# Another order of an attention's operations over five engines, an inverse root as a power on GpSimd, and a function table loaded earlier

## The chip, the cores and the metric

One Trainium2 chip, all 8 NeuronCores. The cores run the same program on different data and do not talk to each other. The time is device microseconds of the slowest core.

## What is computed

A small network over 16 samples, 2 per core, each of 192 tokens of width 64. The first 64 tokens come from an image (wavelet maps, resized and projected), the other 128 are text. Then four residual blocks follow, each after a layer norm: an attention without weights, a feed-forward network for the half of the tokens that a router picks, an attention with 16 query heads and one key and value head, and a mixture of 32 experts. The change lies in the third block:

```
q = h @ wq.T;  k, v = halves of h @ wkv.T          # 16 heads of q, one of k and v, width 64
q = rmsnorm(rope(q)) * q_norm_w;  k = rmsnorm(rope(k)) * k_norm_w
scores = q @ k.T / sqrt(64), only keys at most 128 tokens back and none ahead
out = softmax(scores) @ v;  h = h + concat_heads(out) @ wo.T
rmsnorm(x) = x * rsqrt(mean(x * x) + eps)
```

## The kernel before

The kernel is one straight program. Every engine (SP for DMAs, GpSimd, VectorE, ScalarE, TensorE) has its own list of calls, written out by hand, and runs it in that order; between engines there are only semaphores. An instruction whose semaphore isn't there yet holds all that stands behind it on its engine. So the order of the calls (lines 355 to 360, 551 to 561, 767 to 778 and 1076 to 1091) is the schedule.

A core's 384 rows (2 samples of 192 tokens) are three tiles of 128: tile 0 and tile 1 hold the first 128 tokens of a sample each, tile 2 the last 64 of both. They are worked in the order `ORDER = (0, 2, 1)`, and t0, t1, t2 are the three in this order. Their 16 query heads are worked in halves of eight, k = 0 and 1. For each tile:

- TensorE projects the queries (`queries_projected`, L916), each weight split in two parts. ScalarE squares them (`squares`, L689): for a half that VectorE sums (`query_squares`, L500) in one pass, otherwise in eight passes that add up as they go (L698). The table `SUMMED_BY` (L66) says which.
- VectorE multiplies by cosine and sine (`query_rope`, L485, twice a half, from PSUM). GpSimd adds the two with neighbours swapped (`rotate`, L324).
- ScalarE takes the root of the mean square (`roots`, L705), VectorE its reciprocal (`inverses`, L509). VectorE or GpSimd multiplies the heads by it (`scale`, L515 and L350, by `SCALED_BY`, L67). For the keys: `keys_rotated`, `keys_scaled`, `keys_low` on GpSimd, `key_squares`, `keys_root`, `keys_rounded`, `keys_turned` on ScalarE, `key_rope`, `key_squares`, `key_inverses` on VectorE.
- TensorE transposes the heads (`queries_transposed`, L941). ScalarE copies them out in a rounded form (`high`, L712), VectorE takes what the rounding lost (`low`, L520).
- TensorE makes rough scores in the two S banks (`scores`, L953; two units for tile t0 and t2, four for t1), and VectorE takes the negative row maximum of each (`row_max`, L524). A unit can't start before the maxima of the one before have left the banks.
- TensorE transposes a tile's maxima (`maxima_transposed`), ScalarE copies them (`maxima`, L739), and two small DMAs on SP write them as a row of a matmul operand (`m_rows`, L280).
- TensorE makes the exact transposed scores less the maximum (`exponents`, L987, four steps of eight matmuls for one group; the fourth needs the row that the DMA wrote). ScalarE takes the exponential (`probabilities`, L743).
- TensorE multiplies by the values (`contexts`, L1015, three groups a tile in two banks in turn), which with a column of ones gives the sum too. The sum's reciprocal is VectorE's (`reciprocals`, L532). The division is ScalarE's for tile t0, head by head (L726 to L737), and VectorE's for the others (`normalised`, L538), by `DIVIDED_BY` (L68).
- TensorE transposes the result (`contexts_transposed`, L1044), ScalarE copies it (`contexts`, L760), TensorE projects it (`projected`, L1058).

`warm(n, bank)` (L807) issues n matmuls of ones, 512 columns wide, that nobody reads. All matmuls go through `mm` (L805) and all transposes through L824, so these lines stand in the profile for many places; ScalarE's copies are all L627. After the last projection come the residual sum, the layer norm, and the experts (`residual`, `normed`, `picked` from L564 on), first for tiles t0 and t1 together, then for t2.

ScalarE's functions need a table: Sqrt (with Square and Copy) up to L771, Exp from L772 on, Sqrt again from L777. A first small activation of each loads it at a chosen place.

Of the kernel before, what the change touches and what calls it, by code (L numbers as in the profile page):

```python
# [5 lines left out]
ALU = mybir.AluOpType  # L6
# [9 lines left out]
P = 128  # L16
NB = 16
PAIR = NB // CORES
D = 64
# [5 lines left out]
NH = 16  # L25
# [5 lines left out]
RMS_EPS = 1.1920929e-07  # L31
# [35 lines left out]
SCALED_BY = [("dve", "dve"), ("dve", "pool"), ("pool", "pool")]  # L67
DIVIDED_BY = ("act", "dve", "dve")  # L68
# [15 lines left out]
def early_fusion(nc, first, shapes, masks, weights, wqkv, txt, out):  # L84
    with ExitStack() as ctx:
        def sb(name, shape, dt=F32):
            return ctx.enter_context(nc.sbuf_tensor(name, shape, dt))
# [33 lines left out]
        ln_eps, zeros = sb("ln_eps", [P, 1]), sb("zeros", [P, NH])  # L121
# [55 lines left out]
        qc = signals("q_pe", "rope_dve", "sq_act", "ssq_dve", "root_act", "root_dve", "rot_pool", "m_pool", "m_dve", "tq_pe",  # L177
# [120 lines left out]
        def _(gp):  # L298
            gp.memset(ln_eps[:, :], LN_EPS)
            gp.memset(rms_eps[:, :], RMS_EPS)  # L300
            gp.memset(xa[:, :, :], 1.0)
# [47 lines left out]

            def scale(t, k):  # L350
                gp.wait_ge(qc["rot_pool"], nth(t, k))
                gp.wait_ge(qc["root_dve"], place[t] + 1)
                gp.tensor_tensor(*scale_operands(t, k), ALU.mult).then_inc(qc["m_pool"], 1)
# [4 lines left out]
            keys_rotated(), rotate(t0, 0), keys_scaled(), rotate(t0, 1), keys_low()  # L358
            rotate(t1, 0), rotate(t1, 1), scale(t1, 1), rotate(t2, 0), rotate(t2, 1)
# [3 lines left out]
        def _(ve):  # L363
# [174 lines left out]
            def normalised(t, n):  # L538
                v = 3 * place[t] + n
# [12 lines left out]
            key_rope(), roped(t0, 0), key_squares(), query_squares(t0, 0), query_rope(t0, 1, 0)  # L552
            key_inverses(), inverses(t0), query_rope(t0, 1, 1), scale(t0, 0), roped(t1, 0), scale(t0, 1)
            query_squares(t1, 0), query_squares(t1, 1), roped(t1, 1), inverses(t1), scale(t1, 0)
            row_max(t0, 0), low(t0, 0), low(t0, 1), row_max(t0, 1), low(t1, 0), roped(t2, 0)
            row_max(t1, 0), low(t1, 1), inverses(t2), row_max(t1, 1), roped(t2, 1), row_max(t1, 2)
            row_max(t1, 3), low(t2, 0), low(t2, 1), reciprocals(t0, 0), reciprocals(t0, 1), reciprocals(t0, 2)
            row_max(t2, 0), row_max(t2, 1)
            for t in (t1, t2):
                for n in range(3):  # L560
                    reciprocals(t, n), normalised(t, n)
# [63 lines left out]
        def _(ac):  # L625
# [142 lines left out]
            squares(t0, 0), key_squares(), squares(t0, 1), keys_root(), roots(t0), squares(t1, 0)  # L768
            keys_rounded(), squares(t1, 1), keys_turned(kh, 0, "kh_pe", "kh_act"), high(t0, 0), values()
            high(t0, 1), keys_turned(kl, 1, "kl_pe", "kl_act"), roots(t1), high(t1, 0), maxima(t0), squares(t2, 0), high(t1, 1)  # L770
            squares(t2, 1), roots(t2)  # L771
            ac.activation(scrap[:, 2:3], zeros[:, 2:3], ACT.Exp)  # L772
            probabilities(t0, 0), probabilities(t0, 1), high(t2, 0), maxima(t1), high(t2, 1)
            normalised(t0, 0), probabilities(t1, 0), normalised(t0, 1), normalised(t0, 2)
            contexts(t0, 0), probabilities(t1, 1), contexts(t0, 1), maxima(t2), probabilities(t1, 2)
            probabilities(t2, 0), contexts(t1, 0), probabilities(t2, 1), contexts(t1, 1)
# [26 lines left out]
        def _(pe):  # L803
# [112 lines left out]
            def queries_projected(t):  # L916

                for k in range(2):
                    if place[t] == 2:
                        pe.wait_ge(qc["lo_dve"], k + 1)  # L920
                    dst = bank[B_Q[t, k]][:, :]
                    mm(dst, xsT[:, P * t:P * t + P], w_hi[:, 512 * k:512 * k + 512], True, False)
                    mm(dst, xsT[:, P * t:P * t + P], w_lo[:, 512 * k:512 * k + 512], False, True).then_inc(qc["q_pe"], 1)
# [153 lines left out]
            queries_projected(t0), queries_projected(t1)  # L1077
            warm(11, B_XS), keys_transposed(0), warm(2, B_TQ[0]), queries_transposed(t0, 0), warm(4, B_TQ[1])
            scores(t0, 0, last=False), queries_transposed(t0, 1), warm(2, B_XS), keys_transposed(1)
            scores(t0, 0, first=False), scores(t0, 1), warm(3, B_XS)  # L1080
            queries_transposed(t1, 0), queries_projected(t2), maxima_transposed(t0)
            scores(t1, 0), queries_transposed(t1, 1)
            scores(t1, 1), scores(t1, 2), exponents(t0, 0), scores(t1, 3), exponents(t0, 1)
            queries_transposed(t2, 0), contexts(t0, 0)
            maxima_transposed(t1), queries_transposed(t2, 1), contexts(t0, 1), contexts(t0, 2), scores(t2, 0)
            exponents(t1, 0), contexts_transposed(t0, 0), scores(t2, 1), exponents(t1, 1)
            contexts_transposed(t0, 1), maxima_transposed(t2), exponents(t1, 2), projected(t0)
            contexts(t1, 0), contexts(t1, 1), exponents(t2, 0), contexts(t1, 2), exponents(t2, 1)
# [182 lines left out]
```

## Time and profile before

| | us |
|---|---|
| median of 3 runs | 107.73 (107.47 to 108.61) |
| the profiled execution, slowest core | 107.47 |
| its span, first to last instruction, core 3 | 105.7 |
| spans of the eight cores | 103.0 to 105.7 |
| busy: PE, PEld, DVE, ACT, POOL | 84.1, 56.9, 53.1, 48.2, 21.7 |

The profile is of one execution, on the slowest of its cores. PE is TensorE's matmuls, PEld its weight loads, DVE VectorE, ACT ScalarE, POOL GpSimd. Times are microseconds from the first instruction. PEclk is the clock that TensorE was granted, as a share of 2.4 GHz. A chain of waits goes back from the last instruction, at each step to what released it.

### The profile page before, as it was taken

What the parts mean: (1) busy time and instruction counts of PE and PEld (TensorE: products, weight loads), DVE (VectorE), ACT (ScalarE), POOL (GpSimd) and SP (SyncE); (2) the same over time, 40 slices, a digit from 0 to 9 for tenths busy, and PEclk for the clock granted to TensorE, in tenths of its full rate; (3) what the DMA queues carried; (4) which work ended last, traced back from release to release, by engine and by line L of the source; (5) the groups of instructions that cost most, each with busy time, mean ns of one, the idle gap of its engine ahead of it and who ended that gap; (6) DMA issues with size and microseconds to landing.
All of it is one profiled execution on the core that took longest, in us unless ns stands there. A gap on an engine that the chain in (4) does not pass through costs nothing.

```text
span 105.7 us, 2165 instructions; the slowest of 8 cores (103.0 to 105.7 us)
## 1 busy us (share of the span) xinstructions
PE 84.1 (80%) x844; PEld 56.9 (54%) x844; DVE 53.1 (50%) x167; ACT 48.2 (46%) x151; POOL 21.7 (20%) x32
## 2 busy tenths in 40 slices
PE   4999596999996941994369947649999969898980
PEld 1653462664753522653267737237789759564670
DVE  5653059798289999523894140402004304754540
ACT  5006698271297550029914562391740466523320
POOL 7308005000078946000429000000000000000000
PEclk9999999999999997559755998555799999999999
DMA  2989999000000000000000000000000000000001
GB/s 91 176 268 334 268 306 338 14 3 0 6 0 3 0 0 0 0 0 3 0 0 0 6 3 0 0 0 0 0 9 0 0 0 6 6 0 0 0 6 37
DMA packets 2361, 4.98 MB, mean 47 GB/s; under 512 B 640, under 2 KB 1456, under 8 KB 2352
## 3 DMA queue, kind: packets, MB, share of 16 engines
q1 hardware_dynamic: 1520, 2.75, 9.6%
q0 software_dynamic: 832, 2.10, 7.0%
q8 instruction: 7, 0.11, 0.4%
q14 instruction: 2, 0.02, 0.1%
HBM read 4.72 MB, written 0.10 MB: 46 GB/s over the span
## 4 chain that ended last, share of the span: by engine, by line
PE 62%; DVE 19%; ACT 12%; issue 3%; ACTq 0%; DVEq 0%
PE bank L805 55%; PE bank L824 7%; DVE qa L518 3%; DVE qa L489 3%; DVE negm L530 3%; DVE qb L489 2%; ACT on L735 2%; ACT oT L627 2%; DVE ssq L502 2%; ACT sq L698 2%; ACT p L758 1%; ACT L661 1%; DVE qL L522 1%; DVE h L421 1%; ACT qH L627 1%
## 5 line engine op out<-in xcount | busy, mean ns | idle before, releaser
L805 PE MATMUL bank<-idle 128*128 128x512 bf16 (+1 forms) x90 | 25.1, 423 | 1.5 <-DVE idle L364 1.5
L805 PEld LDWEIGHTS bank<-idle 128*128 128x128 bf16 x90 | 8.9, 111 | 10.5 <-issue 3.8
L758 ACT ACTIVATE p<-bank 128x512 f32<-128x512 f32 (+1 forms) x14 | 7.6, 590 | 14.4 <-PE bank L805 14.4
L805 PE MATMUL bank<-kh,qH 64*128 64x128 f32 (+2 forms) x48 | 6.6, 384 | 7.6 <-DVE negm L530 7.2
L530 DVE TENSOR_REDUCE negm<-bank 128x2 f32<-128x384 f32 (+2 forms) x16 | 8.1, 550 | 8.1 <-PE bank L805 8.1
L328 POOL TENSOR_TENSOR qa<-qa,qb 128x512 f32<-128x512 f32 x6 | 8.5, 1410 | 14.2 <-DVE qb L489 14.1
L805 PEld LDWEIGHTS bank<-kh,qH 64*128 64x128 f32 x48 | 5.4, 277 | 10.1 <-DVE negm L530 7.9
L805 PE MATMUL bank<-vx,p 128*64 128x65 f32 x192 | 8.1, 223 | 3.0 <-ACT on L735 2.2
L536 DVE RECIPROCAL rec<-bank 128x6 f32<-128x6 f32 (+2 forms) x9 | 1.6, 186 | 15.3 <-PE bank L805 15.3
L805 PEld LDWEIGHTS bank<-vx,p 128*64 128x64 f32 x192 | 7.3, 138 | 3.7 <-ACT on L735 2.3
L627 ACT ACTIVATE qH<-bank 128x512 fp32r<-128x512 f32 x6 | 3.6, 595 | 8.3 <-PE bank L824 8.3
L522 DVE TENSOR_TENSOR qL<-bank,qH 128x512 fp32r<-128x512 f32 x6 | 4.0, 683 | 5.2 <-ACT qH L627 5.2
L824 PE MATMUL bank<-fst,on 128*128 128x128 f32 x24 | 4.5, 328 | 2.6 <-ACT on L735 2.3
L824 PEld LDWEIGHTS bank<-fst,on 128*128 128x128 f32 x24 | 3.1, 166 | 4.6 <-issue 4.4
L489 DVE TENSOR_TENSOR qa<-bank,cst 128x512 f32<-128x512 f32 x6 | 4.1, 684 | 2.9 <-ACT sq L698 2.5
L627 ACT ACTIVATE oT<-bank 128x512 f32<-128x512 f32 x6 | 3.6, 601 | 4.1 <-PE bank L824 4.0
L805 PE MATMUL bank<-qH,kh 64*128 64x512 f32 x16 | 5.2, 566 | 0.1
L698 ACT ACTIVATE sq<-bank 128x64 f32<-128x64 f32 x24 | 4.9, 229 | 0.0
L698 ACT ACTIVATION_READ_ACCUMULATOR sq<-bank 128x1 f32 x24 | 4.8, 218 | 0.0
L805 PE MATMUL bank<-qL,kh 64*128 64x512 f32 x16 | 4.5, 496 | 0.0
L824 PE MATMUL bank<-fst,qa 128*128 128x128 f32 x24 | 4.2, 304 | 0.2 <-DVE qa L518 0.2
L805 PE MATMUL bank<-qH,kl 64*128 64x512 f32 x16 | 4.3, 481 | 0.0
(176 smaller groups left out, 165.7 us busy)
## 6 DMA issues: line engine op xcount, KB each, us to landing
qM<-masks POOLq DMA_DIRECT2D x1, 1536.0 KB, 9.7
wts<-weights SPq DMA_DIRECT2D x1, 944.0 KB, 9.4
w_raw<-wqkv SPq DMA_DIRECT2D x1, 576.0 KB, 7.3
wts<-weights SPq DMA_DIRECT2D x1, 353.0 KB, 5.8
mE<-masks POOLq DMA_DIRECT2D x1, 256.0 KB, 5.0
fst<-first SPq DMA_DIRECT2D x1, 244.0 KB, 2.8
cst<-shapes SPq DMA_DIRECT2D x1, 192.0 KB, 7.3
mS<-masks POOLq DMA_DIRECT2D x1, 192.0 KB, 5.0
```

Of the source, the lines that this page charges most:

```text
L328: gp.tensor_tensor(x, x, y[:, :, ::-1], ALU.add).then_inc(qc["rot_pool"], 1)
L489: ve.tensor_tensor(dst[:, t, 8 * k:8 * k + 8, :].rearrange("q h (i c) -> q h i c", c=2), q, angle[:, t, :, :].unsqueeze(1).broadcast_to([P ...
L502: ve.tensor_reduce(ssq[:, q_cols(t, k)], sq[:, k, :].rearrange("q (h d) -> q h d", h=8), AX_X, ALU.add).then_inc(qc["ssq_dve"], 1)
L518: ve.tensor_tensor(*scale_operands(t, k), ALU.mult).then_inc(qc["m_dve"], 1)
L522: ve.tensor_tensor(pairs(qL, t, k), turned(t, k), pairs(qH, t, k).bitcast(F32), ALU.subtract).then_inc(qc["lo_dve"], 1)
L530: ve.tensor_reduce(negm[:, at:at + count], src, AX_X, ALU.max, negate=True).then_inc(c["s_dve"], 1)
L627: return ac.activation(dst, src, ACT.Copy)
L698: ins = ac.activation(sq[:, k, cols], bank[B_Q[t, k]][:, cols], ACT.Square, accum_out=ssq[:, at:at + 1])
L735: ins = ac.activation(dst[:, h // 2, h % 2, :] if t == 2 else dst[:, h, :], src[:, h, 0:D], ACT.Copy, scale=rec[:, v, h:h + 1])
L758: ac.activation(dst.rearrange("s h t -> s (h t)"), bank[B_E[par]][rows, :], ACT.Exp).then_inc(c["e_act"], 1)
L805: return pe.matmul(dst, lhsT, rhs, start=start, stop=stop, skip_group_check=True)
L824: ins = pe.transpose(dst[0:cols, at:at + rows], s, eye)
```

## The change

It does five things. The order of the calls from the ropes on is another on GpSimd, VectorE, ScalarE and TensorE, and so are the places and lengths of the fillers. The products of t1 are both GpSimd's (before, VectorE had one), and the division of t0 is VectorE's in place of ScalarE's; the reciprocal of a sum now stands right before its division for every tile. For t2 the inverse root is no longer Sqrt on ScalarE and a reciprocal on VectorE but two operations on GpSimd: the mean plus eps, and its power to -0.5. The table for Exp is loaded before the squares of t2 and no longer after them. And `queries_projected` does one half at a call, so that the halves of t2 can stand apart.

```diff
-SCALED_BY = [("dve", "dve"), ("dve", "pool"), ("pool", "pool")]
-DIVIDED_BY = ("act", "dve", "dve")
+SCALED_BY = [("dve", "dve"), ("pool", "pool"), ("pool", "pool")]
+DIVIDED_BY = ("dve", "dve", "dve")
...
+            gp.memset(minus_half[:, :], -0.5)
...
+            def inverse_roots(t):
...
+                cols = slice(q_cols(t, 0).start, q_cols(t, 1).stop)
+                for k in range(2):
+                    gp.wait_ge(*summed(t, k))
+                gp.tensor_scalar(nx[:, cols], ssq[:, cols], 1.0 / D, RMS_EPS, ALU.mult, ALU.add).then_inc(qc["ms_pool"], 1)
+                gp.wait_ge(qc["ms_pool"], 1)
+                gp.tensor_tensor(ny[:, cols], nx[:, cols], minus_half[:, :], ALU.pow).then_inc(qc["root_pool"], 1)
...
-                gp.wait_ge(qc["root_dve"], place[t] + 1)
+                if place[t] == 2:
+                    gp.wait_ge(qc["root_pool"], 1)
+                else:
+                    gp.wait_ge(qc["root_dve"], place[t] + 1)
...
-            keys_rotated(), rotate(t0, 0), keys_scaled(), rotate(t0, 1), keys_low()
-            rotate(t1, 0), rotate(t1, 1), scale(t1, 1), rotate(t2, 0), rotate(t2, 1)
+            keys_rotated(), rotate(t0, 0), rotate(t0, 1), keys_scaled(), keys_low()
+            rotate(t1, 0), scale(t1, 0), rotate(t1, 1), scale(t1, 1), inverse_roots(t2), rotate(t2, 0), rotate(t2, 1)
...
+                reciprocals(t, n)
...
-            key_rope(), roped(t0, 0), key_squares(), query_squares(t0, 0), query_rope(t0, 1, 0)
-            key_inverses(), inverses(t0), query_rope(t0, 1, 1), scale(t0, 0), roped(t1, 0), scale(t0, 1)
-            query_squares(t1, 0), query_squares(t1, 1), roped(t1, 1), inverses(t1), scale(t1, 0)
-            row_max(t0, 0), low(t0, 0), low(t0, 1), row_max(t0, 1), low(t1, 0), roped(t2, 0)
-            row_max(t1, 0), low(t1, 1), inverses(t2), row_max(t1, 1), roped(t2, 1), row_max(t1, 2)
-            row_max(t1, 3), low(t2, 0), low(t2, 1), reciprocals(t0, 0), reciprocals(t0, 1), reciprocals(t0, 2)
-            row_max(t2, 0), row_max(t2, 1)
+            key_rope(), roped(t0, 0), query_squares(t0, 0), roped(t0, 1), key_squares(), inverses(t0)
+            scale(t0, 0), key_inverses(), scale(t0, 1), roped(t1, 0), query_squares(t1, 0), query_squares(t1, 1)
+            query_rope(t1, 1, 0), row_max(t0, 0), inverses(t1), query_rope(t1, 1, 1), row_max(t0, 1)
+            low(t0, 0), low(t0, 1), low(t1, 0), row_max(t1, 0), query_rope(t2, 0, 0), row_max(t1, 1)
+            query_rope(t2, 0, 1), query_rope(t2, 1, 0), row_max(t1, 2), query_rope(t2, 1, 1)
+            row_max(t1, 3), low(t1, 1)
+            normalised(t0, 0), low(t2, 0), low(t2, 1), row_max(t2, 0), normalised(t0, 1), row_max(t2, 1)
+            normalised(t0, 2)
...
-                    reciprocals(t, n), normalised(t, n)
+                    normalised(t, n)
...
-            squares(t0, 0), key_squares(), squares(t0, 1), keys_root(), roots(t0), squares(t1, 0)
-            keys_rounded(), squares(t1, 1), keys_turned(kh, 0, "kh_pe", "kh_act"), high(t0, 0), values()
-            high(t0, 1), keys_turned(kl, 1, "kl_pe", "kl_act"), roots(t1), high(t1, 0), maxima(t0), squares(t2, 0), high(t1, 1)
-            squares(t2, 1), roots(t2)
+            squares(t0, 0), squares(t0, 1), key_squares(), roots(t0), squares(t1, 0), squares(t1, 1)
+            keys_root(), values(), keys_rounded(), high(t0, 0), high(t0, 1), keys_turned(kh, 0, "kh_pe", "kh_act")
+            keys_turned(kl, 1, "kl_pe", "kl_act"), roots(t1)
...
-            probabilities(t0, 0), probabilities(t0, 1), high(t2, 0), maxima(t1), high(t2, 1)
-            normalised(t0, 0), probabilities(t1, 0), normalised(t0, 1), normalised(t0, 2)
-            contexts(t0, 0), probabilities(t1, 1), contexts(t0, 1), maxima(t2), probabilities(t1, 2)
-            probabilities(t2, 0), contexts(t1, 0), probabilities(t2, 1), contexts(t1, 1)
+            high(t1, 0), maxima(t0), squares(t2, 0), high(t1, 1), squares(t2, 1)
+            probabilities(t0, 0), probabilities(t0, 1), maxima(t1), high(t2, 0), high(t2, 1)
+            probabilities(t1, 0), probabilities(t1, 1), maxima(t2), probabilities(t1, 2)
+            contexts(t0, 0), contexts(t0, 1), probabilities(t2, 0), probabilities(t2, 1)
+            contexts(t1, 0), contexts(t1, 1)
...
-            def queries_projected(t):
...
-                for k in range(2):
-                    if place[t] == 2:
-                        pe.wait_ge(qc["lo_dve"], k + 1)
-                    dst = bank[B_Q[t, k]][:, :]
-                    mm(dst, xsT[:, P * t:P * t + P], w_hi[:, 512 * k:512 * k + 512], True, False)
-                    mm(dst, xsT[:, P * t:P * t + P], w_lo[:, 512 * k:512 * k + 512], False, True).then_inc(qc["q_pe"], 1)
+            def queries_projected(t, k):
...
+                if place[t] == 2:
+                    pe.wait_ge(qc["lo_dve"], k + 1)
+                dst = bank[B_Q[t, k]][:, :]
+                mm(dst, xsT[:, P * t:P * t + P], w_hi[:, 512 * k:512 * k + 512], True, False)
+                mm(dst, xsT[:, P * t:P * t + P], w_lo[:, 512 * k:512 * k + 512], False, True).then_inc(qc["q_pe"], 1)
...
-            queries_projected(t0), queries_projected(t1)
-            warm(11, B_XS), keys_transposed(0), warm(2, B_TQ[0]), queries_transposed(t0, 0), warm(4, B_TQ[1])
-            scores(t0, 0, last=False), queries_transposed(t0, 1), warm(2, B_XS), keys_transposed(1)
-            scores(t0, 0, first=False), scores(t0, 1), warm(3, B_XS)
-            queries_transposed(t1, 0), queries_projected(t2), maxima_transposed(t0)
-            scores(t1, 0), queries_transposed(t1, 1)
-            scores(t1, 1), scores(t1, 2), exponents(t0, 0), scores(t1, 3), exponents(t0, 1)
-            queries_transposed(t2, 0), contexts(t0, 0)
-            maxima_transposed(t1), queries_transposed(t2, 1), contexts(t0, 1), contexts(t0, 2), scores(t2, 0)
-            exponents(t1, 0), contexts_transposed(t0, 0), scores(t2, 1), exponents(t1, 1)
-            contexts_transposed(t0, 1), maxima_transposed(t2), exponents(t1, 2), projected(t0)
-            contexts(t1, 0), contexts(t1, 1), exponents(t2, 0), contexts(t1, 2), exponents(t2, 1)
-            contexts_transposed(t1, 0), contexts_transposed(t1, 1), contexts(t2, 0), projected(t1), contexts(t2, 1)
-            contexts(t2, 2), contexts_transposed(t2, 0), warm(1, B_S[1]), contexts_transposed(t2, 1)
-            warm(3, B_S[1]), projected(t2)
+            for t in ORDER[:2]:
+                queries_projected(t, 0), queries_projected(t, 1)
+            warm(15, B_XS), queries_transposed(t0, 0), warm(2, B_XS), queries_transposed(t0, 1)
+            keys_transposed(0), warm(2, B_TQ[3]), keys_transposed(1), scores(t0, 0), warm(6, B_XS), scores(t0, 1), warm(3, B_XS)
+            queries_transposed(t1, 0), maxima_transposed(t0), queries_projected(t2, 0), scores(t1, 0)
+            queries_projected(t2, 1), queries_transposed(t1, 1), scores(t1, 1), exponents(t0, 0), scores(t1, 2)
+            pe.wait_ge(qc["lo_dve"], 3)
+            warm(4, B_TQ[2]), scores(t1, 3), exponents(t0, 1), maxima_transposed(t1), contexts(t0, 0)
+            queries_transposed(t2, 0), queries_transposed(t2, 1), exponents(t1, 0), scores(t2, 0), contexts(t0, 1)
+            exponents(t1, 1), scores(t2, 1), contexts(t0, 2), exponents(t1, 2), maxima_transposed(t2)
+            contexts_transposed(t0, 0), contexts_transposed(t0, 1), contexts(t1, 0), exponents(t2, 0)
+            contexts(t1, 1), exponents(t2, 1), contexts(t1, 2), contexts(t2, 0), contexts_transposed(t1, 0)
+            contexts_transposed(t1, 1), contexts(t2, 1), contexts(t2, 2), projected(t0), contexts_transposed(t2, 0)
+            contexts_transposed(t2, 1), projected(t1), warm(2, 4), projected(t2)
```

## Rows read from the trace of the kernel before

**Rows 1.** The page: the span; busy time by engine; the ending chain by engine.
```profile
span 105.7 us, 2165 instructions; the slowest of 8 cores (103.0 to 105.7 us)
...
PE 84.1 (80%) x844; PEld 56.9 (54%) x844; DVE 53.1 (50%) x167; ACT 48.2 (46%) x151; POOL 21.7 (20%) x32
...
PE 62%; DVE 19%; ACT 12%; issue 3%; ACTq 0%; DVEq 0%
```

**Rows 2.** Windows: stretch, its length, busy us per engine, PEclk, DMA share, GB/s.
```profile
38.20:41.75 3.55, 0.00 (x0) 0.03 (x1) 3.45 (x6) 0.29 (x2) 2.63 (x2) 0.92 0.00 0
...
41.75:47.40 5.65, 5.60 (x22) 3.64 (x22) 2.54 (x5) 0.61 (x2) 0.00 (x0) 0.50 0.00 0
...
61.90:64.07 2.17, 0.01 (x2) 0.01 (x1) 0.80 (x3) 1.34 (x6) 0.00 (x0) 1.00 0.02 4
...
63.00:63.30 0.30, 0.00 (x0) 0.00 (x0) 0.00 (x0) 0.30 (x3) 0.00 (x0) 1.00 0.06 14
...
65.00:75.30 10.30, 8.01 (x45) 5.62 (x43) 2.15 (x5) 4.82 (x16) 0.00 (x0) 0.50 0.00 0
...
75.30:84.72 9.42, 9.42 (x161) 7.83 (x160) 2.12 (x6) 3.19 (x9) 0.00 (x0) 1.00 0.01 3
```

**Rows 3.** The waits: who waited for whom, us in total, times, longest.
```profile
DVE qa L489 <- ACT sq L698: 2.5, 1, 2.5
...
PE bank L824 <- ACT on L735: 2.3, 1, 2.3
...
PE bank L805 <- ACT on L735: 2.2, 1, 2.2
```

**Rows 4.** The ending chain in order of time: start us, us, what.
```profile
37.37 0.60 DVE qa L489
...
40.45 1.21 DVE negm L530 x2
...
47.56 1.68 ACT sq L698 x16
...
50.55 0.94 DVE negm L530 x2
...
75.43 9.36 PE bank L805 x159
```

**Rows 5.** Timeline of GpSimd and VectorE: start, us, engine, line, operation.
```profile
1.44 0.11 POOL L305 MEMSET zeros<- 128x16 f32 x1
...
32.86 0.68 DVE L518 TENSOR_TENSOR qa<-qa,ny 128x512 f32<-128x512 f32 x1
...
38.64 1.26 POOL L328 TENSOR_TENSOR qa<-qa,qb 128x512 f32<-128x512 f32 x1 [1.33 <-DVE qb L489]
...
38.88 1.57 DVE L518 TENSOR_TENSOR qa<-qa,ny 128x512 f32<-128x512 f32 x1
...
41.57 1.27 DVE L522 TENSOR_TENSOR qL<-bank,qH 128x512 fp32r<-128x512 f32 x2
...
56.13 2.05 POOL L353 TENSOR_TENSOR qa<-qa,ny 128x512 f32<-128x512 f32 x2
```

**Rows 6.** Timeline of ScalarE and TensorE, 60 to 83 us.
```profile
60.77 0.27 ACT L627 ACTIVATE mT<-bank 16x128 fp32r<-16x128 f32 x1 [0.33 <-PE bank L824]
...
64.07 0.80 PE L805 MATMUL bank<-vx,p 128*64 128x65 f32 x20 [2.16 <-ACT on L735]
...
65.83 0.63 PE L805 MATMUL bank<-qH,kh 64*128 64x512 f32 x2
...
81.25 0.50 PE L805 MATMUL bank<-qH,kh 64*128 64x512 f32 x2
...
82.38 0.44 PE L805 MATMUL bank<-vp,p 128*64 128x130 f32 x4
```

**Rows 7.** Timeline of TensorE, 90 to 94 us.
```profile
90.18 0.63 PE L824 MATMUL bank<-fst,on 128*128 128x128 f32 x4 [0.33 <-DVE on L549]
...
93.29 0.41 PE L824 MATMUL bank<-fst,xd 128*64 128x128 f32 x2
```

More of the change, by code:

```diff
@@ L120, in early_fusion @@
         wqk = sb("wqk", [P, D])
-        ln_eps, zeros = sb("ln_eps", [P, 1]), sb("zeros", [P, NH])
+        ln_eps, zeros, minus_half = sb("ln_eps", [P, 1]), sb("zeros", [P, NH]), sb("minus_half", [P, NH])
         rms_eps = sb("rms_eps", [P, 1])
@@ L175, in early_fusion @@
                     "rotk_pool", "kw_pool", "kroot_act", "kroot_dve", "mk_pool", "khi_act", "klo_pool", "kh_pe", "kl_pe", "kh_act", "kl_act")
-        qc = signals("q_pe", "rope_dve", "sq_act", "ssq_dve", "root_act", "root_dve", "rot_pool", "m_pool", "m_dve", "tq_pe",
+        qc = signals("q_pe", "rope_dve", "sq_act", "ssq_dve", "root_act", "root_dve", "ms_pool", "root_pool", "rot_pool", "m_pool", "m_dve", "tq_pe",
                      "hi_act", "lo_dve")
```

## The prediction

> **What bounds the kernel now.** I read the span line first, then the busy shares and the shares of the ending chain, then a table by stage with the granted clock, then the waits, and last the chain and the timeline. The profiled core spans 105.7 us, the quickest of the eight, with the same program, 103.0 [rows 1]. TensorE is busy 80% of the span and has 62% of the ending chain [rows 1], but that is an average. The table by stage shows what it hides. The granted clock is 0.50 (1.2 GHz, the lower of its two levels) in two long stretches, 41.75 to 47.40 and 65.00 to 75.30, and in a third of some 6 us between them [rows 2]. Each of these falls of the clock came after TensorE had stood idle: 3.55 us before the first, 2.17 before the last [rows 2], about 2.5 before the one between. Shorter gaps, up to 1 us, were not followed by a fall. And why TensorE stood idle the waits tell: twice, for 2.2 and 2.3 us, it waited for ScalarE's division of tile t0 (L735), whose bank or result the next contexts and transposes needed [rows 3]. VectorE in turn waited 2.5 us for ScalarE's squares of the last tile (L698), with row maxima queued behind the rope that waited [rows 3]. So between 38 and 75 us the end is set by orders in which an engine waits for work that stands late in another's queue, and then by the low clock that follows. From 75.43 on, seven groups of matmuls run in one piece of 9.36 us at full clock [rows 2, 4], so there TensorE itself is the bound.
>
> **The change, part by part.** Call the tiles t0, t1, t2 in the order worked (0, 2, 1). I follow the new queues with durations of rows, up to the first exponents of t1 (stage A and B), then to the last context transposes (C), then to the end (D).
>
> *A, up to the first row maximum.* Up to the first rope (29.4 us) nothing moves. VectorE then runs four ropes and a sum of squares of t0, each 0.60 [rows 4], the keys' sum and the reciprocal: 33.0. Now GpSimd's rotation of (t0,1) is ahead of the keys' product and runs from 32.6 to 33.9 (1.26 [rows 5]), and VectorE's first product meets it. Alone such a product takes 0.68; beside GpSimd's rotation the one at 38.88 took 1.57, ending 0.55 after the rotation [rows 5]. So it ends at 34.45, about 0.8 lost. The second product ends at 35.2, three ropes and two sums of squares at 38.2. The keys come later than before: product on GpSimd, rounding, transposes, two query copies and the key copies on ScalarE, first scores: 38.7. The maxima of t0 start at 38.8, where before they started at 40.4 [rows 4]: 1.6 early. The loss at the product is inside that.
>
> *B, up to the first exponents of t1.* VectorE is the bound until the last rope of t2. Its queue from 38.8: two maxima of 1.21 and about 0.75 (half the columns), three of 0.94, five ropes of 0.60, three low parts of 0.65 (two took 1.27 [rows 5]), a reciprocal: 1.21 + 0.75 + 2.82 + 3.0 + 1.95 + 0.1 = 9.8 [rows 4, 5]. Waits for scores that follow a maximum at once add an estimated 0.7. The last rope ends at 49.3. The squares of t2 (two of 1.68 [rows 4]) now come before the first exponentials on ScalarE and end near 47.0, just ahead of the ropes that need them; without that cover each us late is a us of the end. Then GpSimd: rotation 1.26, two products 2.05 [rows 5], 52.7, and the transposes 0.5: the exponents of t1 start at 53.3 and not at 65.8 [rows 6]: 12.5 early. Of the other things that this start needs none ends later: the first contexts end near 52.1, and the row that the DMA writes (it moved its last bytes by 63.3, some 2.3 us after a copy that ended at 61.04 [rows 2, 6]) is there at 54.0, when the fourth step asks for it.
>
> The mean and the power for t2 stand on GpSimd between squares (47.0) and the first rotation of t2. The trace has no power. Below, a 128x16 memset took 0.11; above, a 128x512 sum 1.26 [rows 5], with 32 times the columns: 0.2 to 2.5 us for the two instructions. I take 0.9, near the lower row, as the shape is that one. The last rope ends at 49.3 and the first rotation takes 1.26, so 1.0 is covered; the upper end costs 1.5. The exponents' table (loaded ahead, in a gap of ScalarE after 39) costs nothing: ScalarE waits there for the transposes of t1. The added wait of TensorE for the third low part has the fourth scores of t1 behind it; the part is there at 43.5, the wait comes at 47.3, so it is nothing. Extra fillers (15 for 11, 6, 4) run where TensorE would wait.
>
> The products of t1 move to GpSimd. A product takes 1.02 there (2.05 for two) and 0.68 on VectorE alone, but 1.57 beside a rotation [rows 5]. I count the move at nothing, since VectorE is the fuller queue. (The Trainium skill, GPSIMD Engine Reference, Engine selection, says that elementwise work of two inputs belongs on VectorE, about twice as fast; by it the two products cost up to 0.7 us more, 93.2 in place of 92.5.)
>
> *C, TensorE's own queue.* From here it holds the same groups as before, and they are dense. The seven groups of the 9.36 piece [rows 4]; the two other exponents of t1, 1.13 each (81.25 to 82.38, with the switch of shapes [rows 6]): 2.26; two scores, an estimated 0.85 each: 1.7; two contexts of t0, 0.80 each [rows 6]: 1.6; the maxima 0.15; four context transposes at 0.5 (0.64 with the latency [rows 7]): 2.0; 64 matmuls of t2's contexts at 0.04: 2.5. Sum 19.6. Two waits are left: the copy of t2's maxima and the exponentials before the first contexts of t1, 0.3; the division that waits for t1's transposes, 0.25. The division of t0 on VectorE (0.8 a piece) ends long before its readers. So the last transposes start at 53.3 + 20.1 = 73.4, where before they start at 90.18 [rows 7]: 16.8 early.
>
> *D, the tail.* Before, the next stage's transposes start 3.11 after that point (93.29 [rows 7]). Now the projection of t1 stands behind the last two transposes, and the first sum, norm and root of the next stage follow it: two transposes 0.9, projection 1.1, sum to scaled row 1.9: 3.95, 0.84 later. The rest, 105.7 - 93.29 = 12.4, is the same.
>
> Sum: 73.4 + 3.95 + 12.4 = 89.8 of span, plus the 1.77 that the profiled execution (107.47) has around its span: 91.5. The metric takes the slowest of eight cores, and these lay 2.7 apart with the clock [rows 1]; I add 1.0 and get 92.5. The profiled execution is 0.26 below the median of the runs, which I leave in that allowance.
>
> **Rivals.**
> 1. *The clock still falls, in part.* New gaps of about 1.2 us (33.2 to 34.5) and several of 0.3 stand between 33 and 38, and TensorE waits for VectorE's maxima after that. Against it: no gap is as long as the shortest that was followed by a fall, 2.17. One fall of 5 us in A or B and one in C, at up to twice the duration of what runs in them, cost 2 and 3 us, some more by a wait: about 98.
> 2. *The power is slow.* At the upper end, 2.5 us, the rotations of t2 start 1.5 late, and TensorE's wait of 0.5 before t2's transposes becomes 2.0, near the 2.17 after which the clock fell. With a fall of 10 us in C at up to twice the duration this is 1.5 + 5, up to 99. For it speaks that no row has a power or a sum over so few columns, against it that the memset of the same shape took 0.11. (The Trainium skill, GPSIMD Engine Reference, Instruction dispatch, puts some 6 us on the first call of a newly loaded library; if the power were one, the sum would be 92.5 + 5 = 97.5 before any fall of the clock. No run here shows it.)
> 3. *Slower: the clock stays at 1.2 GHz through B and C.* Place: 35 to 73.4. At 0.50 TensorE's work takes up to twice as long: C's 19.6 becomes up to 39; in B six scores that VectorE waits for become 0.5 longer each. Price up to 22, 114. It decides from some 16 us lost, or 32 of these 38 us at the low level. For it: before, 22 of 34 us were. Against: before, three idle times of over 2 us led there, and these three go.
> 4. *It doesn't do what it says:* another queue, such as ScalarE's, holds the maxima back, and the end stays within 1% of 107.7. For it only that three queues are reordered at once; ScalarE was busy 46% [rows 1].
>
> **How the numbers follow.** The forecast 92.5 (88.5 to 95.5) has 0.61; the first rival 0.20; the second 0.10, the third 0.06, the fourth 0.03. The low end leaves out the waits of B and C (0.7 + 0.55), the 1.0 of the cores, the 0.8 at the contended product and 0.9 of tail. The high end, 99.0, takes in the first rival and half of the second; 0.09 to 0.12 stays above it and some 0.05 below. Faster by over 1%, about the least that a measurement of this kernel can tell: 0.61 + 0.20 + 0.10 = 0.91, and 0.01 of the third: 0.92. Within 1%: 0.03. Slower: 0.05.
>
> **What would show it.** The maxima of t0 near 38.8; the last rope of t2 near 49.3; the first exponents of t1 near 53.3; the last context transposes near 73.4; clock 1.00 in every stage from 30 us on; no wait over 1.3 us on TensorE between 30 and 75. The two instructions of the power under 1 us. The prediction is wrong if the clock falls for over 10 us in all, if a power takes over 2 us, or if the last transposes start after 82.

## The result and the profile after

The kernel after takes 94.82 us (median of ten runs, 93.61 to 97.86), before 107.64 on the same chip (ten runs, 106.94 to 108.61). The ratio is 0.8775, with a 95% interval of 0.8731 to 0.8818; it leaves out runs in which one die was disturbed, so it lies a little below the quotient of the two medians. The forecast was 92.5 (88.5 to 99.0). The direction came as predicted, and so did the dates up to VectorE's last rope. One term, the power on GpSimd, cost more than three times what was taken for it, and more than its upper bound; the dates behind it came 2 to 3 us late.

The profiled execution after took 93.56 us. The page, answering to [rows 1]:

```profile
span 91.6 us, 2163 instructions; the slowest of 8 cores (89.8 to 91.6 us)
...
PE 78.2 (85%) x846; PEld 52.1 (57%) x852; DVE 53.0 (58%) x168; ACT 44.1 (48%) x134; POOL 25.0 (27%) x36
...
PE 55%; DVE 12%; ACT 11%; issue 8%; POOL 7%; DMA 4%; POOLq 1%; DVEq 0%; ACTq 0%
```

GpSimd was not in the ending chain before; now it has 7% of it. The windows say where, with the columns of [rows 2]:

```profile
38.00:43.00 5.00, 4.89 (x36) 2.81 (x36) 4.05 (x10) 2.87 (x8) 2.87 (x4) 1.00 0.00 0
43.00:49.00 6.00, 4.93 (x38) 3.24 (x40) 5.61 (x11) 4.80 (x35) 2.44 (x3) 1.00 0.01 1
49.00:54.00 5.00, 2.58 (x39) 1.82 (x38) 2.71 (x6) 1.35 (x3) 5.00 (x5) 1.00 0.01 2
54.00:57.80 3.80, 3.66 (x16) 2.65 (x18) 1.38 (x2) 1.20 (x2) 0.95 (x1) 0.55 0.02 4
57.80:63.70 5.90, 5.90 (x87) 4.70 (x85) 3.31 (x8) 2.17 (x4) 0.00 (x0) 1.00 0.00 0
63.70:72.40 8.70, 8.27 (x148) 6.92 (x146) 2.23 (x7) 4.67 (x11) 0.00 (x0) 1.00 0.01 3
```

The three long stretches at the low level are gone; in their place stands one of some 3.4 us. All eight cores of this execution have it (mean clocks 0.963 to 0.981). In the window before it GpSimd is busy for all of its 5.00 us, and TensorE for 2.58. GpSimd's timeline (start, us, engine, line, operation; in brackets the idle time before) shows with what:

```profile
47.27 0.20 POOL L356 TENSOR_SCALAR nx<-ssq 128x16 f32<-128x16 f32 x1 [3.48 <-ACT sq L713]
47.55 2.94 POOL L358 TENSOR_TENSOR ny<-nx,minus_half 128x16 f32<-128x16 f32 x1
50.47 2.48 POOL L329 TENSOR_TENSOR qa<-qa,qb 128x512 f32<-128x512 f32 x2
52.92 2.04 POOL L366 TENSOR_TENSOR qa<-qa,ny 128x512 f32<-128x512 f32 x2
```

The power over 16 columns takes 2.94 us, longer than the two rotations of t2 behind it together. They were to start near 48, and start at 50.47. The waits, as [rows 3], name no division by ScalarE any more; TensorE's longest between 30 and 75 us is this:

```profile
PE bank L839 <- POOL qa L366: 2.0, 1, 2.0
```

And TensorE's timeline from there on, which answers to [rows 6, 7]:

```profile
54.01 2.12 PE L839 MATMUL bank<-fst,qa 128*128 128x128 f32 x8 [1.96 <-POOL qa L366]
56.06 0.80 PE L820 MATMUL bank<-qH,kh 64*128 64x512 f32 x2
...
75.83 1.09 PE L839 MATMUL bank<-fst,on 128*128 128x128 f32 x8
...
79.99 0.41 PE L839 MATMUL bank<-fst,xd 128*64 128x128 f32 x2 [0.37 <-DVE xd L602]
```

The exponents of t1 start at 56.06, the last context transposes at 75.83 (90.18 before), the next stage's transposes at 79.99 (93.29 before).

### The profile page after: what moved, and what is told of

It reads as the page before. It is cut to its first block, busy times and chain, and to the rows that moved or that the text cites. A ratio compares the mean times of both kernels' runs of the same rounds, so it can differ in the third digit from the quotient of the medians.

```text
span 91.6 us, 2163 instructions; the slowest of 8 cores (89.8 to 91.6 us)
## 1 busy us (share of the span) xinstructions
PE 78.2 (85%) x846; PEld 52.1 (57%) x852; DVE 53.0 (58%) x168; ACT 44.1 (48%) x134; POOL 25.0 (27%) x36
## 4 chain that ended last, share of the span: by engine, by line
PE 55%; DVE 12%; ACT 11%; issue 8%; POOL 7%; DMA 4%; POOLq 1%; DVEq 0%; ACTq 0%
PE bank L820 49%; PE bank L839 6%; DMA fst<-first 4%; ACT sq L713 4%; POOL ny L358 3%; DVE qa L502 1%; ACT L676 1%; DVE qb L502 1%; POOL qa L366 1%; POOL ks L348 1%; POOLq L85 1%; POOL kk L343 1%; DVE negm L543 1%; DVE h L434 1%; DVE qL L535 1%
## 5 line engine op out<-in xcount | busy, mean ns | idle before, releaser
L820 PE MATMUL bank<-idle 128*128 128x512 bf16 (+1 forms) x92 | 24.6, 407 | 2.1 <-DVE idle L377 1.4
L329 POOL TENSOR_TENSOR qa<-qa,qb 128x512 f32<-128x512 f32 x6 | 7.6, 1266 | 1.0 <-DVE qb L502 1.0
L839 PEld LDWEIGHTS bank<-fst,qa 128*128 128x128 f32 x24 | 3.1, 156 | 4.7 <-POOL qa L366 2.8
L820 PEld LDWEIGHTS bank<-kh,qH 64*128 64x128 f32 x48 | 3.7, 190 | 3.4 <-DVE negm L543 2.5
L563 DVE TENSOR_TENSOR on<-bank,rec 128x384 f32<-128x384 f32 (+2 forms) x9 | 4.6, 513 | 1.3 <-PE bank L839 1.1
L820 PE MATMUL bank<-kh,qH 64*128 64x128 f32 (+2 forms) x48 | 4.3, 280 | 1.2 <-DVE negm L543 0.9
L366 POOL TENSOR_TENSOR qa<-qa,ny 128x512 f32<-128x512 f32 x4 | 4.1, 1039 | 2.1 <-DVE ny L526 2.1
L647 ACT ACTIVATE rs<-mv,ln_eps 128x3 f32<-128x3 f32 (+2 forms) x5 | 1.5, 295 | 6.0 <-DVE mv L402 4.6
L820 PE MATMUL bank<-qH,kh 64*128 64x512 f32 x16 | 4.0, 494 | 0.0
```

Of the source, the lines that this page charges most:

```text
L329: gp.tensor_tensor(x, x, y[:, :, ::-1], ALU.add).then_inc(qc["rot_pool"], 1)
L563: ve.tensor_tensor(dst, src, by, ALU.mult).then_inc(c["o_dve"], 1)
L820: return pe.matmul(dst, lhsT, rhs, start=start, stop=stop, skip_group_check=True)
L839: ins = pe.transpose(dst[0:cols, at:at + rows], s, eye)
```

## The experiments

The theory after the result: most of the gain is the clock and the division, the order adds some 5 us, and the power, by its length and by the fall of the clock behind it, takes some 3 back. The rivals: the power's time is a price of its first call; the fall has another cause; the power itself, or the table loaded ahead, is what pays. Nine kernels were run; beside them the kernel before took 107.4 to 107.6.

**1. Is the power slow, or only its first call?** After, with three powers more on GpSimd where it is idle, at 11 us; nobody reads their results.

```diff
+            gp.memset(half64[:, :], 0.5)
...
-            masks_loaded(), a_hx()
+            masks_loaded()
+            for n, w in enumerate((16, 16, 4)):
+                gp.tensor_tensor(pw64[:, n, 0:w], half64[:, 0:w], half64[:, 0:w], ALU.pow)
+            a_hx()
```

> Three powers more on GpSimd in an idle stretch near 11 us, 128x16, 128x16 and 128x4, each of 0.5 to the 0.5, read by nobody. Theory (the power costs by the column): 2.9, 2.9 and 0.7 us, and the power of t2 later stays 2.9. Rival (a cost of the first call): about 2.9 for the first, under 0.5 for the second and third, and under 0.5 for the power of t2. A third way (a fixed cost of each call): 2.9 for all four. The time: as the changed kernel by the theory and the third way, 2 us less by the rival.

One run, 94.32 us. The line of the three powers by itself (count; shortest, median and longest in ns; first and last start):

```profile
L373 POOL TENSOR_TENSOR pw<-half x3: 1132/2923/2974, 10.9 to 16.7; 128x16 f32<-128x16 f32 x2, 128x4 f32<-128x4 f32 x1
```

and GpSimd's timeline at the power that the kernel reads:

```profile
47.46 2.90 POOL L360 TENSOR_TENSOR ny<-nx,minus_half 128x16 f32<-128x16 f32 x1
```

The first call takes 2.97 us, the second 2.92, a call 30 us later 2.90: it is the operation and not its first call. (The Trainium skill, GPSIMD Engine Reference, Instruction dispatch, puts some 6 us on the first call of a newly loaded kernel; the three calls here show no such time.) Four columns take 1.13, so a column costs (2.92 - 1.13) / 12 = 0.15 us, and some 0.5 is fixed.

**2. The power in two halves,** each ahead of its rotation, so that the first lies beside VectorE's ropes.

```diff
-            def inverse_roots(t):
+            def inverse_roots(t, k):
...
-                gp.tensor_tensor(ny[:, cols], nx[:, cols], minus_half[:, :], ALU.pow).then_inc(qc["root_pool"], 1)
+                gp.tensor_tensor(ny[:, cols], nx[:, cols], minus_half[:, 0:8], ALU.pow).then_inc(qc["root_pool"], 1)
...
-            rotate(t1, 0), scale(t1, 0), rotate(t1, 1), scale(t1, 1), inverse_roots(t2), rotate(t2, 0), rotate(t2, 1)
+            rotate(t1, 0), scale(t1, 0), rotate(t1, 1), scale(t1, 1), inverse_roots(t2, 0), rotate(t2, 0), inverse_roots(t2, 1), rotate(t2, 1)
```

> The mean and the power of t2 in two halves of 8 columns, the first as soon as the first half's squares are summed (44.9 us, GpSimd idles from 43.8 to 47.3), the second between the two rotations. Theory (cost by the column, and the power is on the path): 1.5 us for each power, the first one hidden, the products of t2 end near 53.4 and not at 55.0, TensorE's wait before the transposes of t2 is 0.5 and not 2.0, its clock doesn't fall there; 1.5 to 2.2 us less than the changed kernel, ratio to before 0.856 to 0.864. Rival (a fixed cost of each call): 2.9 each, the products end near 55.4, the ratio stays 0.875 to 0.885.

91.40 us (91.16 to 92.83, six runs), ratio to before 0.8503 [0.8462, 0.8543]: clear of the 0.8775 of after. GpSimd's timeline:

```profile
45.38 1.68 POOL L357 TENSOR_TENSOR ny<-nx,minus_half 128x8 f32<-128x8 f32 x1
47.33 1.27 POOL L329 TENSOR_TENSOR qa<-qa,qb 128x512 f32<-128x512 f32 x1 [0.28 <-DVE qb L501]
...
48.97 1.65 POOL L357 TENSOR_TENSOR ny<-nx,minus_half 128x8 f32<-128x8 f32 x1
50.59 1.27 POOL L329 TENSOR_TENSOR qa<-qa,qb 128x512 f32<-128x512 f32 x1
51.82 2.04 POOL L365 TENSOR_TENSOR qa<-qa,ny 128x512 f32<-128x512 f32 x2
```

and TensorE's:

```profile
52.92 0.66 PE L838 MATMUL bank<-fst,qa 128*128 128x128 f32 x4 [0.82 <-POOL qa L365]
53.92 0.65 PE L838 MATMUL bank<-fst,qa 128*128 128x128 f32 x4 [0.35 <-POOL qa L365]
54.50 0.50 PE L819 MATMUL bank<-qH,kh 64*128 64x512 f32 x2
...
77.72 0.41 PE L838 MATMUL bank<-fst,xd 128*64 128x128 f32 x2 [0.37 <-DVE xd L601]
```

The products end 1.1 earlier (53.86 for 54.97). TensorE waits 0.82 and 0.35 where it waited 1.96, its clock is 1.00 from 54.0 to 57.8 where it was 0.55, and the exponents of t1 start 1.6 earlier. No core of this execution has the fall (mean clocks 0.997 to 1.000) that all eight had after. The next stage's transposes start 2.3 earlier (77.72 for 79.99): 1.1 of it is GpSimd's, and the other 1.2 the low clock's (0.5 in the transposes, 0.7 in the first exponents). The medians lie about 3 us apart; the rest of that is not followed here.

**3. The old root, in the new order:** Sqrt on ScalarE and the reciprocal on VectorE, the exponents' table loaded after them.

```diff
-            rotate(t1, 0), scale(t1, 0), rotate(t1, 1), scale(t1, 1), inverse_roots(t2), rotate(t2, 0), rotate(t2, 1)
+            rotate(t1, 0), scale(t1, 0), rotate(t1, 1), scale(t1, 1), rotate(t2, 0), rotate(t2, 1)
...
-            query_rope(t2, 0, 1), query_rope(t2, 1, 0), row_max(t1, 2), query_rope(t2, 1, 1)
+            query_rope(t2, 0, 1), query_rope(t2, 1, 0), row_max(t1, 2), inverses(t2), query_rope(t2, 1, 1)
...
+            high(t1, 0), maxima(t0), squares(t2, 0), high(t1, 1), squares(t2, 1), roots(t2)
             ac.activation(scrap[:, 2:3], zeros[:, 2:3], ACT.Exp)
-            high(t1, 0), maxima(t0), squares(t2, 0), high(t1, 1), squares(t2, 1)
...
```

> The inverse root of t2 as before the change (Sqrt on ScalarE, a reciprocal on VectorE), with Exp's table loaded after it; the new order is kept. Theory (the order brings the gain, the power only costs): the products of t2 end near 52.8, the exponentials of t0 come 1.9 later but TensorE waits for t2 longer than for them; exponents of t1 start near 53.6 and not at 56.1; 2.0 to 2.6 us less than the changed kernel, ratio 0.853 to 0.860. Rival (the power is what makes room on ScalarE, and the table load ahead what gains): the exponentials of t0 set the end, 0.5 to 2 us more, ratio 0.882 to 0.896.

91.73 us (90.89 to 93.15, six runs), ratio 0.8495 [0.8458, 0.8532]. As the kernel stands after, the power gains nothing: without it the same order is some 3 us faster, and no different from the split. On the profiled core (one of eight with a fall of the clock) the products end at 52.93, but on this core TensorE does not gain all of it:

```profile
48.96 0.47 PE L808 MATMUL bank<-kh,qH 64*128 64x192 f32 x4 [0.55 <-DVE negm L531]
...
51.89 1.57 PE L808 MATMUL bank<-vx,p 128*64 128x65 f32 x24 [0.35 <-ACT p L761]
53.39 1.93 PE L827 MATMUL bank<-fst,qa 128*128 128x128 f32 x8
55.25 0.50 PE L808 MATMUL bank<-qH,kh 64*128 64x512 f32 x2
```

The granted clock is 0.50 here from 52 to 55 us, and the transposes take 1.93 where the same eight took 1.09 on another core of this execution at 1.00. No wait from 43 us on is marked longer than 0.55 us. The exponents start at 55.25 on this core and at 51.94 on that other one. But that core is 1.8 ahead from the first query rope on (27.77 for 29.61), so only some 1.5 of the difference is the low clock; put back by 1.8, its start is 53.8, beside the 53.6 that was expected.

**4. The old order with fillers in TensorE's four longest idle times.** Nothing else is computed and the order stays; the last nine fillers wait for VectorE's fifth low part, so that they run where TensorE stood idle.

```diff
-            scores(t0, 0, first=False), scores(t0, 1), warm(3, B_XS)
+            scores(t0, 0, first=False), warm(16, B_XS), scores(t0, 1), warm(3, B_XS)
...
-            scores(t1, 0), queries_transposed(t1, 1)
+            scores(t1, 0), queries_transposed(t1, 1), warm(11, B_E[0])
...
-            maxima_transposed(t1), queries_transposed(t2, 1), contexts(t0, 1), contexts(t0, 2), scores(t2, 0)
-            exponents(t1, 0), contexts_transposed(t0, 0), scores(t2, 1), exponents(t1, 1)
+            maxima_transposed(t1), queries_transposed(t2, 1), contexts(t0, 1), warm(9, B_S[1]), contexts(t0, 2), scores(t2, 0)
+            exponents(t1, 0)
+            pe.wait_ge(qc["lo_dve"], 5)
+            warm(9, B_X[0]), contexts_transposed(t0, 0), scores(t2, 1), exponents(t1, 1)
```

> The kernel before, its order unchanged, with 16, 11, 9 and 9 filler matmuls where TensorE stood idle for 3.55, 2.55, 2.17 and 2.3 us. Theory (of the gain, the larger part is the clock that falls after idle time): granted clock 1.00 from 38 to 75, matmuls of the three low stretches (22 us) take about half, of which the waits give back a part: 98 to 102, ratio 0.91 to 0.95. Rival (the waits on other engines set the end, the clock only fills them): over 105.6, ratio above 0.98.

100.23 us (99.22 to 100.27, four runs), ratio 0.9286 [0.9243, 0.9329]: 7.4 us for matmuls that compute nothing. One core of eight kept a fall; the windows of a core without one:

```profile
41.75:47.40 5.65, 5.29 (x39) 3.49 (x38) 3.14 (x7) 2.93 (x21) 0.00 (x0) 1.00 0.00 1
...
51.50:58.00 6.50, 5.91 (x79) 4.34 (x77) 3.60 (x7) 3.51 (x7) 3.28 (x3) 1.00 0.01 3
...
68.00:80.00 12.00, 11.17 (x188) 9.24 (x189) 2.12 (x6) 5.00 (x13) 0.00 (x0) 1.00 0.01 2
```

and its ending chain in order of time:

```profile
58.47 1.34 ACT on L735 x6
...
63.46 1.03 ACT on L735 x5
```

What is left of the old order is there too: ScalarE's division stays in the chain twice.

**5. The old order with the division of t0 on VectorE,** no fillers.

```diff
-DIVIDED_BY = ("act", "dve", "dve")
+DIVIDED_BY = ("dve", "dve", "dve")
...
-            row_max(t1, 3), low(t2, 0), low(t2, 1), reciprocals(t0, 0), reciprocals(t0, 1), reciprocals(t0, 2)
-            row_max(t2, 0), row_max(t2, 1)
+            row_max(t1, 3), low(t2, 0), low(t2, 1), reciprocals(t0, 0), normalised(t0, 0)
+            reciprocals(t0, 1), normalised(t0, 1), reciprocals(t0, 2), normalised(t0, 2), row_max(t2, 0), row_max(t2, 1)
...
-            normalised(t0, 0), probabilities(t1, 0), normalised(t0, 1), normalised(t0, 2)
+            probabilities(t1, 0)
```

> The kernel before with one part of the change alone: the division of t0 on VectorE (three divisions right after their reciprocals, before the maxima of t2), not head by head on ScalarE. Theory (the two waits of 2.2 and 2.3 us for ScalarE's division, and the fall of the clock behind them, are a large part of the gain): no idle time over 1.5 us on TensorE from 60 to 75, clock 1.00 there, 5 to 8 us less than before, ratio 0.925 to 0.955. Rival (TensorE waits for something else as long, since the order is the old one): ratio above 0.98.

101.46 us (100.65 to 101.61, four runs), ratio 0.9432 [0.9365, 0.9499]. The windows:

```profile
41.75:47.40 5.65, 5.47 (x22) 3.67 (x22) 2.72 (x6) 0.60 (x1) 0.00 (x0) 0.50 0.00 0
...
51.50:58.00 6.50, 5.01 (x29) 4.06 (x31) 4.82 (x11) 2.94 (x6) 3.50 (x4) 0.52 0.00 0
...
65.00:75.00 10.00, 10.00 (x151) 7.91 (x151) 2.91 (x7) 4.71 (x11) 0.00 (x0) 1.00 0.01 2
```

The kernel before had this in the second of these stretches:

```profile
51.50:58.00 6.50, 5.20 (x29) 4.25 (x31) 4.82 (x10) 2.80 (x5) 3.51 (x4) 0.50 0.00 0
```

The first two falls stay and the third, 65 to 75 us in [rows 2], is gone: that one was behind the wait for ScalarE's division.

**6. Both: the division on VectorE, and the first two of the fillers of 4,** in the old order.

```diff
-DIVIDED_BY = ("act", "dve", "dve")
+DIVIDED_BY = ("dve", "dve", "dve")
...
-            scores(t0, 0, first=False), scores(t0, 1), warm(3, B_XS)
+            scores(t0, 0, first=False), warm(16, B_XS), scores(t0, 1), warm(3, B_XS)
...
-            scores(t1, 0), queries_transposed(t1, 1)
+            scores(t1, 0), queries_transposed(t1, 1), warm(11, B_E[0])
...
```

> The kernel before with the division of t0 on VectorE and with the first two of the four fillers (16 and 11 matmuls where TensorE idled for 3.55 and 2.55 us); the order of the ropes, maxima, scores and exponents is the old one. Theory (clock and division give about two thirds of the gain, the order of the queues the rest): clock 1.00 from 38 to 75 but for one short fall, 96.5 to 99, ratio 0.895 to 0.92, and the last rope of t2 still ends near 54. Rival (clock and division are all of it, the order only a way to them): as the changed kernel, 94.4 or less, ratio 0.88 or below. Second rival (the two overlap, since both only remove the same low stretches): 100 to 101.5, ratio 0.93 to 0.945.

96.82 us (96.37 to 97.3, four runs), ratio 0.9048 [0.8941, 0.9154]; clock 1.00 from 38 to 84 us on the profiled core. So the clock and the division together are worth 10.6 us of the old order (10.2 by the ratio, known to about 1 us). The rest comes with the new order: VectorE's last rope of t2 starts at 51.49 here, sooner than expected but behind the 48.66 of the new order. VectorE's timeline:

```profile
51.49 0.68 DVE L489 TENSOR_TENSOR qb<-bank,cst 128x512 f32<-128x512 f32 x1
```

**7. After without the fillers that the change adds ahead of the exponents of t0** (11 in place of 15, and neither the 6 nor the 4; the wait for the third low part stays).

```diff
-            warm(15, B_XS), queries_transposed(t0, 0), warm(2, B_XS), queries_transposed(t0, 1)
-            keys_transposed(0), warm(2, B_TQ[3]), keys_transposed(1), scores(t0, 0), warm(6, B_XS), scores(t0, 1), warm(3, B_XS)
+            warm(11, B_XS), queries_transposed(t0, 0), warm(2, B_XS), queries_transposed(t0, 1)
+            keys_transposed(0), warm(2, B_TQ[3]), keys_transposed(1), scores(t0, 0), scores(t0, 1), warm(3, B_XS)
...
-            warm(4, B_TQ[2]), scores(t1, 3), exponents(t0, 1), maxima_transposed(t1), contexts(t0, 0)
+            scores(t1, 3), exponents(t0, 1), maxima_transposed(t1), contexts(t0, 0)
```

> The changed kernel without the fillers that the change added in its first half: 11 and not 15 before the first transposes, none of the 6 after the first scores, none of the 4 before the last scores of t1. Theory (they hold the clock through the waits for VectorE): TensorE idles 2.1, 1.5 and 1.5 us there, the clock falls between 34 and 50, 1 to 3 us more, ratio 0.887 to 0.905. Rival (no gap is long enough for a fall, and TensorE isn't the bound there): ratio 0.873 to 0.882 as with them.

96.52 us (96.12 to 96.76, four runs), ratio 0.8986 [0.8912, 0.9060], some 2 us over after. The clock is below 1.00 in every stretch from 38 to 63.7 us; two of them:

```profile
38.00:43.00 5.00, 3.60 (x28) 2.48 (x28) 3.94 (x8) 1.99 (x5) 2.86 (x4) 0.78 0.00 0
...
49.00:54.00 5.00, 3.53 (x39) 2.62 (x39) 3.04 (x6) 1.43 (x4) 5.00 (x3) 0.71 0.00 0
```

The order alone does not keep the clock: the fillers do a part of it.

**8. After with the exponents' table loaded behind the squares of t2,** not ahead of them.

```diff
-            ac.activation(scrap[:, 2:3], zeros[:, 2:3], ACT.Exp)
             high(t1, 0), maxima(t0), squares(t2, 0), high(t1, 1), squares(t2, 1)
+            ac.activation(scrap[:, 2:3], zeros[:, 2:3], ACT.Exp)
```

> The changed kernel with Exp's table loaded after the squares of t2 and not ahead of them. Theory (ScalarE's exponentials are not what TensorE waits for at t2, the power and the products are): the exponentials of t0 come 1.5 later, the first contexts 0.4 to 0.6 later, the transposes of t2 start at the same time; ratio 0.874 to 0.883. Rival (the table load ahead is worth its length): 1.3 to 1.5 us more, ratio 0.889 to 0.893.

93.95 us (93.86 to 95.28, four runs), ratio 0.8795 [0.8723, 0.8868]: the same as after. So the table loaded ahead is worth nothing that these runs can tell. ScalarE's timeline has the load between squares and exponentials; TensorE's longest wait from 30 to 75 us is still the one for a GpSimd product, 1.7 us here:

```profile
45.62 1.28 ACT L787 ACT_TABLE_LOAD   x1
...
47.02 1.05 ACT L773 ACTIVATE p<-bank 64x512 f32<-64x512 f32 x2
```

**9. The split of 2, with one product of t2 on VectorE** beside GpSimd's rotation, and the projection of t1 ahead of the last context transposes.

```diff
-SCALED_BY = [("dve", "dve"), ("pool", "pool"), ("pool", "pool")]
+SCALED_BY = [("dve", "dve"), ("pool", "pool"), ("dve", "pool")]
...
-            row_max(t1, 3), low(t1, 1)
+            row_max(t1, 3), low(t1, 1), scale(t2, 0)
...
-            contexts_transposed(t1, 1), contexts(t2, 1), contexts(t2, 2), projected(t0), contexts_transposed(t2, 0)
-            contexts_transposed(t2, 1), projected(t1), warm(2, 4), projected(t2)
+            contexts_transposed(t1, 1), contexts(t2, 1), contexts(t2, 2), projected(t0), projected(t1), contexts_transposed(t2, 0)
+            contexts_transposed(t2, 1), warm(4, 4), projected(t2)
```

> The split power, the product of the first half of t2 on VectorE (idle there from 51.1), and the projection of t1 ahead of the last two context transposes, with 4 fillers for 2 behind them. Theory: both products of t2 are done near 53.2 and not at 53.9, 0.6 us less; the next stage's first transposes start 0.4 us earlier; ratio 0.838 to 0.846. Rival (the product on VectorE and the rotation on GpSimd wait for each other, and the last projection becomes the late one): ratio 0.848 to 0.856 as with the split alone.

90.62 us (90.25 to 92.54, six runs), ratio 0.8445 [0.8397, 0.8494]: the fastest kernel here, below before and after, though the interval overlaps the split's, so that its own edits are not shown to gain. The two products overlap now. VectorE's timeline:

```profile
51.13 1.37 DVE L533 TENSOR_TENSOR qa<-qa,ny 128x512 f32<-128x512 f32 x1
```

and GpSimd's:

```profile
52.03 1.37 POOL L365 TENSOR_TENSOR qa<-qa,ny 128x512 f32<-128x512 f32 x1
```

Each takes 1.37 where alone it took 0.68 and 1.02 [rows 5] (VectorE's lies beside the end of GpSimd's last rotation too, which runs to 51.95); they end at 52.50 and 53.40, against 53.86 for the second with the split alone.

## Why the prediction held, and which step failed

*The bound of before* was read rightly. The clock alone is worth 7.4 us (experiment 4), the division alone 6.1 (5), both 10.6 (6), less than their sum of 13.5, since each also removes the third fall. With the power shortened the new kernel gains 16.2 (2), so the rest of the change, the order above all, adds some 5.6 (5.9 by the ratios, known to about 1 us). The power as it stands takes about 3 back (2, 3), and the earlier table adds nothing that shows (8).

*Stage A* came within a hundredth: the contended first product ends at 34.44 (34.45 predicted), the first row maximum starts at 38.80 (38.8).

*Stage B* held as far as VectorE sets it: the squares of t2 end at 47.10 (47.0), the last rope at 49.34 (49.3). The two products moved to GpSimd took 1.04 and 1.05 and lay beside other work, as did the fillers, the wait for the third low part and the table. TensorE's waits name a GpSimd product only once, for t2, so the 0.7 us of the move did not reach the end. (The Trainium skill, GPSIMD Engine Reference, Engine selection, would keep such products on VectorE as about twice as fast; the durations agree in the direction, with 1.04 for 0.68, a factor of 1.5.)

*The step that failed is the power.* Mean and power were taken at 0.9 us, with 2.5 as the upper bound; they took 0.20 + 2.94. The lower row was a memset and the upper a sum over 32 times the columns, and neither bounds a power: by the column it costs 0.15 us, where the sum costs 1.26 / 512 = 0.0025. The prediction had set 2 us for a power as the mark from which it would be wrong, and this was passed: by its own sign it was wrong here. Of the seven things that were to show it, the first two dates came, and the other five did not. Of the excess of 2.2 us nothing was covered: the products end at 54.97 and not at 52.7.

*The clock.* "Clock 1.00 in every stage" and "no wait over 1.3 us on TensorE" missed with it. The second rival's mechanism came: the wait grew to 1.96 and the clock fell, but for some 3.4 us and not for 10. Behind the last product, which came at 54.97, the second four transposes of t2 took 1.12 where the split's took 0.65. So these start at 56.06, 2.8 after the predicted 53.3: 2.3 by the power, 0.5 by the slow transposes beyond the 0.6 counted.

*Stage C* took 75.83 - 56.06 = 19.8 us (20.1 predicted). That includes the low clock: the first of these exponents took 1.78 (56.06 to 57.84) where the split took 1.03, so at full clock the sum would have been about 1 us too long. *Stage D* took 4.16 to the next transposes (3.95). From there to the end it was 11.6 and not "the same" 12.4. The computation was indeed the same, 9.5 from the transposes to the start of the last sum in both, but from there 2.1 passed to the end where 2.9 did before; why is not shown. The sum then ends at 91.6 by +2.76 - 0.33 + 0.21 - 0.80 on the predicted 89.75. Around the span lay 1.96 (1.77), and the median of all ten runs is 1.26 above the profiled execution where 1.0 was allowed for the cores. That allowance put the 2.7 us between the cores of the kernel before down to the clock. But of the 2.7 between its longest and its shortest span, 1.5 were there at the first query rope (29.44 and 27.97 us), ahead of every fall in [rows 2]. So the 2.3 us by which the forecast missed are 1.8 in the span, 0.2 around it and 0.3 in the allowance; the power with its fall is more than all of the first, and a shorter C and end hide a part of it. That the forecast missed by no more is in part luck: C and the end erred the other way.

What stays open: which of the many moves in the order, the products of t1 and the halves of `queries_projected` among them, gives how much of the 5.6 us was not tried. Nor do the runs show why single cores lose the clock where the others, with the same program, keep it.

## What to carry to other kernels

Follow each engine's queue with durations of rows to the point where the next engine is the bound; done so, dates up to 20 us away came out within a tenth of a microsecond here. An operation that no row shows is bounded by its kind before its size: when the nearest rows are of another kind, the upper end belongs far out, or the step off the path, and a long operation ahead of a chain is cut so that its first half lies beside other work. Before an order is rearranged for TensorE's idle time, fillers in that time tell cheaply how much of the loss is only the clock.

## What the runs showed of the hardware that was not expected

- A power on GpSimd costs 2.90 to 2.97 us over 128x16, 1.65 to 1.68 over 128x8 and 1.13 over 128x4, in the first call as in later ones.
- Idle time does not tell by itself whether the clock falls. It fell after TensorE had waited 1.96 us (after), but on one core of (4) also after a wait of 1.13, and on one of (3) with no marked wait above 0.55, while it stayed at 1.00 behind 0.82 and 0.35 (2). The prediction's argument, that no new gap is as long as the shortest one that was followed by a fall, was not safe.
- Cores with the same program are up to 1.9 us apart before any of the falls told of here. After, the first query rope starts at 27.62 us on the earliest core and at 29.48 on the latest, and their spans are 89.8 and 91.6. So dates of two cores are compared from an instruction that both run, and not from their first.
